# Reordering the software-pipelined attention stream of an adaLN block with attention and a mixture of experts

## The diff under test

The loops have two slots more (NT + 10), the order of the calls in the loop of each of the four engines is another, and the later operations have larger delays: the output projection goes from s - 5 to s - 6, the second norm from s - 6 to s - 7, the transpose of h2 from s - 6 to s - 8, the router from s - 7 to s - 9, the choice of experts up to s - 10. The waits of TensorE on the readers of v_bank and y_bank follow the new order. The operations themselves, their number, tiles and buffers are the same.

```diff
--- before.py
+++ after.py
@@ -546,36 +546,36 @@
                 if live(k, LAST):
                     copy_shared(0, m)
 
-            for s in range(NT + 8):
-                silu_fill(s - 3, 0)
-                silu_fill(s - 5, 3)
+            for s in range(NT + 10):
+                mask_q(s - 2)
+                copy_k(s - 2)
+                copy_oT(s - 5)
                 silu_qk(s - 1)
-                normalize_x2(s - 6)
+                normalize_x2(s - 7)
+                silu_fill(s - 4, 2)
+                copy_fill(s - 4, 2)
+                silu_fill(s - 4, 3)
+                gate_tanh(s - 2)
+                copy_fill(s - 4, 3)
+                copy_g1T(s - 1)
+                silu_fill(s - 6, 4)
+                copy_v(s - 2)
+                copy_fill(s - 6, 4)
+                first_norm(s)
+                copy_fill(s - 3, 0)
+                copy_o(s - 3)
+                silu_fill(s - 3, 1)
+                silu_fill(s - 6, 5)
+                copy_fill(s - 3, 1)
+                copy_fill(s - 8, 5)
                 copy_mod(s - 2, 0)
-                silu_fill(s - 4, 2)
-                copy_fill(s - 5, 3)
-                silu_fill(s - 5, 4)
-                copy_v(s - 2)
-                gate_tanh(s - 2)
-                first_norm(s)
-                copy_o(s - 3)
-                copy_fill(s - 4, 2)
                 copy_mod(s - 2, 1)
-                copy_g1T(s - 1)
-                copy_fill(s - 3, 0)
                 copy_mod(s - 2, 2)
                 copy_mod(s - 2, 3)
                 modulate(s)
                 square(s - 3)
-                silu_fill(s - 3, 1)
-                copy_fill(s - 5, 4)
-                silu_fill(s - 6, 5)
-                copy_fill(s - 6, 5)
-                copy_h2T(s - 6)
-                copy_fill(s - 3, 1)
-                mask_q(s - 1)
-                copy_k(s - 1)
-                copy_oT(s - 4)
+                copy_h2T(s - 8)
+                silu_fill(s - 2, 0)
 
             act.wait_ge(logits_done, NT)
             act.activation(shared_th[:, :], logits[:, :, E], ACT.Tanh, scale=0.5).then_inc(gate_th_done, 1)
@@ -704,22 +704,22 @@
                 if live(k, LAST):
                     shared_mult(0, m)
 
-            for s in range(NT + 8):
+            for s in range(NT + 10):
+                mult_fill(s - 4, 1)
+                mult_fill(s - 5, 3)
+                rstd(s - 6, 2)
+                decay_keys(s - 3)
+                mult_fill(s - 10, 4)
+                mult_fill(s - 10, 5)
+                rms_norm(s - 4)
                 rotate_sin(s - 1)
-                mult_fill(s - 8, 4)
-                scale_h2(s - 6)
-                shift_h2(s - 6)
-                rstd(s - 5, 2)
-                mult_fill(s - 8, 5)
-                mult_fill(s - 4, 1)
+                scale_h2(s - 7)
+                mult_fill(s - 4, 2)
                 rstd(s, 0)
+                shift_h2(s - 7)
                 rstd(s - 2, 1)
-                second_rstd(s - 5)
                 mult_fill(s - 3, 0)
-                mult_fill(s - 5, 3)
-                decay_keys(s - 2)
-                mult_fill(s - 4, 2)
-                rms_norm(s - 3)
+                second_rstd(s - 6)
 
             for q in range(1, EARLY):
                 for m in range(SM):
@@ -978,39 +978,39 @@
                     dve.tensor_scalar(before[:, :], iota_f[:, :], token_id[:, 0:1], None, ALU.is_gt).then_inc(before_done, 1)
                     dve.tensor_scalar(row_value[:, :], token_id[:, :], 1.0 / P, 1.0, ALU.mult, ALU.add).then_inc(before_done, 1)
 
-            for s in range(NT + 8):
+            for s in range(NT + 10):
+                statistics(s - 2, 1, [1, 2])
+                scale_wo(s - 7, 1)
+                mask_scores(s - 3, 0)
+                choice_onehot(s - 10)
                 statistics(s, 0, [0])
+                decay_queries(s - 2)
+                mask_scores(s - 3, 2)
                 update_state(s - 4)
+                choice_mask(s - 10)
                 statistics(s - 5, 2, [6, 7])
-                copy_choice(s - 8)
+                copy_fold(s - 2)
+                statistics(s - 2, 2, [3, 4, 5])
                 rotate_cos(s - 1)
-                choice_onehot(s - 8)
-                choice_mask(s - 8)
-                statistics(s - 2, 1, [1, 2])
                 scale_wo(s - 3, 0)
-                add_residual(s - 5)
+                add_residual(s - 6)
                 gate_rows(s - 4, 1)
-                statistics2(s - 5)
                 rotate_sum(s - 1)
-                statistics(s - 2, 2, [3, 4, 5])
-                aggregate2(s - 5)
-                copy_logits(s - 7)
+                statistics2(s - 6)
+                normalize_output(s - 4)
+                copy_logits(s - 9)
                 copy_mod_cols(s)
-                top_experts(s - 7)
+                aggregate2(s - 6)
+                top_experts(s - 9)
+                expert_index(s - 9)
+                gate_output(s - 3)
                 gate_rows(s - 2, 0)
+                copy_choice(s - 9)
+                route_tables(s - 9)
                 mask_state(s - 3)
-                gate_output(s - 3)
-                normalize_output(s - 4)
-                scale_wo(s - 5, 1)
+                mask_scores(s - 2, 3)
                 mean_square(s - 3)
-                route_tables(s - 7)
-                mask_scores(s - 2, 3)
-                mask_scores(s - 2, 0)
                 mask_scores(s - 2, 1)
-                copy_fold(s - 1)
-                mask_scores(s - 2, 2)
-                expert_index(s - 7)
-                decay_queries(s - 1)
 
             for b in range(B):
                 dve.wait_ge(h2_stored[b], 16 * NCH)
@@ -1205,7 +1205,7 @@
                 pe.wait_ge(hT_done, k + 1)
                 at_least(pe, state_new_done, min(k - 1, CARRIED))
                 if not live(k - 2, 0, CARRIED - 1):
-                    at_least(pe, th_done, k)
+                    at_least(pe, v_done, k)
                 for c in range(KC):
                     last = pe.matmul(v_bank[:, :], hT[k % B][:, c, :], w_vg[:, c, :], start=(c == 0), stop=(c == KC - 1))
                 last.then_inc(vg_ready, 1)
@@ -1273,7 +1273,7 @@
                     return
                 pe.wait_ge(k_dec_done, k + 1)
                 pe.wait_ge(v_done, k + 1)
-                at_least(pe, th_done, min(k + 2, NT))
+                at_least(pe, v_done, min(k + 2, NT))
                 if not live(k + 1):
                     at_least(pe, state_new_done, min(k, CARRIED))
                 for r in range(NR):
@@ -1285,11 +1285,11 @@
                 if not live(k):
                     return
                 pe.wait_ge(o_copied, k + 1)
-                at_least(pe, logits_done, k - 3)
-                if not live(k - 4):
-                    at_least(pe, x2_done, k - 1)
+                at_least(pe, logits_done, k - 5)
+                if not live(k - 6):
+                    at_least(pe, x2_done, k - 2)
                     at_least(pe, oT_done, k - 1)
-                    at_least(pe, h2T_done, k - 3)
+                    at_least(pe, h2T_done, k - 5)
                     at_least(pe, o_g_done, k)
                 for r in range(NR):
                     last = pe.transpose(y_bank[:, r * P:(r + 1) * P], oP[k % B][:, r, :], ident[:, :])
@@ -1299,11 +1299,11 @@
                 if not live(k):
                     return
                 pe.wait_ge(o_n_done, k + 1)
-                at_least(pe, h2T_done, k - 1)
-                if not live(k - 2):
+                at_least(pe, h2T_done, k - 3)
+                if not live(k - 4):
                     at_least(pe, o_g_done, min(k + 2, NT))
-                    at_least(pe, logits_done, k - 2)
-                    at_least(pe, x2_done, k)
+                    at_least(pe, logits_done, k - 4)
+                    at_least(pe, x2_done, k - 1)
                     at_least(pe, oT_done, k)
                 for c in range(KC):
                     last = pe.transpose(y_bank[:, c * P:(c + 1) * P],
@@ -1316,11 +1316,11 @@
                 pe.wait_ge(oT_done, k + 1)
                 if k < B:
                     pe.wait_ge(w_og_done, k + 1)
-                at_least(pe, oT_done, k + 1)
-                if not live(k):
-                    at_least(pe, h2T_done, k - 1)
-                    at_least(pe, o_g_done, min(k + 2, NT))
-                    at_least(pe, logits_done, k - 2)
+                at_least(pe, oT_done, min(k + 2, NT))
+                if not live(k + 1):
+                    at_least(pe, h2T_done, k - 2)
+                    at_least(pe, o_g_done, min(k + 3, NT))
+                    at_least(pe, logits_done, k - 3)
                     at_least(pe, x2_done, k)
                 for c in range(KC):
                     last = pe.matmul(y_bank[:, 0:D], oT[k % B][:, c, :], w_og[k % B][:, c, :], start=(c == 0), stop=(c == KC - 1))
@@ -1330,11 +1330,11 @@
                 if not live(k):
                     return
```

(60 more changed lines are left out.)

## What the kernel has to compute

```python
x = L0_attn_x                                    # (2, 1024, 256)
mod = (silu(L0_c) @ L0_wmod).reshape(2, 6, 1, -1)
sa, ca, ga, sb, cb, gb = (mod[:, i] for i in range(6))
ga, gb = (sign(g) * max(|g|, 0.25) for g in (ga, gb))
h = layernorm(x) * (1 + ca) + sa
# attention: 16 heads of 16, chunks of 128 rows, a decaying state S carried from chunk to chunk
q, k, v = rotate(silu(h @ Wq)), rotate(silu(h @ Wk)), h @ Wv
scores = einsum('bthd,bshd->bhts', qi, ki) * D
o = einsum('bhts,bshd->bthd', scores, vi) + einsum('bthd,bhde->bthe', qi * decay_q, S)
S = lam_C * S + einsum('bshd,bshe->bhde', ki * decay_k, vi)
o = group_rmsnorm(o * sigmoid(h @ Wg1 @ Wg2)) * norm_weight
x = x + ga * (o @ Wo)
h = layernorm(x) * (1 + cb) + sb
# FFN: router (top 4 of 16 experts), experts of width 176, and a shared expert of width 704
top_w, top_i = top_k(softmax(h @ gate_w.T), 4)
x = x + gb * (shared(h) * sigmoid(h @ shared_gate_vec.T) + sum_over_top(expert(h)))
```

## Where the time went without the edit

| what | value |
|---|---|
| time, median of 3 | 535.25 us (535.09 to 535.73) |
| the profiled execution: time, span | 535.01 us, 533.2 us |
| busy, PE / DVE / ACT / POOL | 494.5 / 305.1 / 209.2 / 326.5 us |
| busy from 40 to 60 us, PE / DVE / ACT / POOL | 18.44 / 19.54 / 10.75 / 15.62 us |
| busy from 80 to 120 us, PE / DVE / ACT / POOL | 40.00 / 37.38 / 23.13 / 32.81 us |
| busy from 160 to 190 us, PE / DVE / ACT / POOL | 27.02 / 18.08 / 11.44 / 17.81 us |
| busy from 190 to 210 us, PE / DVE / ACT / POOL | 15.14 / 9.91 / 6.69 / 8.88 us |

### Its profile

The page is one execution under the profiler, slowest core; times in us unless marked ns, Lnnn a source line. Parts: engine busy times, 40 slices in busy tenths (PEclk is TensorE's granted clock), DMA queues, the critical chain, the costliest instruction groups (busy, mean ns, idle before and its releaser), DMA issues.

```text
span 533.2 us, 9731 instructions
## 1 busy us (share of the span) xinstructions
PE 494.5 (93%) x2778; PEld 325.8 (61%) x2778; DVE 305.1 (57%) x882; ACT 209.2 (39%) x552; POOL 326.5 (61%) x342
## 2 busy tenths in 40 slices
PE   4998999999997987988999999999999999999936
PEld 3455666666665545645677777777777767546424
DVE  1489999998999346995122232222222222058996
ACT  2364665565654342243233333343343333330210
POOL 2336988787886562024477777777777777553350
PEclk9999999999999997999999999999999999999968
DMA  9991000000000005600233333233333333157451
GB/s 268 363 377 68 11 12 20 13 11 21 11 12 22 10 20 101 129 0 20 60 104 105 98 104 106 98 109 100 101 106 101 109 100 100 51 186 236 132 176 59
DMA packets 30070, 51.06 MB, mean 96 GB/s; under 512 B 6523, under 2 KB 21771, under 8 KB 29899
## 3 DMA queue, kind: packets, MB, share of 16 engines
q0 software_dynamic: 9888, 29.11, 17.4%
q1 hardware_dynamic: 18203, 18.73, 11.6%
q10 hardware_dynamic: 1936, 2.65, 1.6%
HBM read 35.93 MB, written 14.55 MB: 95 GB/s over the span
## 4 chain that ended last, share of the span: by engine, by line
PE 72%; DVE 14%; issue 5%; POOL 4%; DMA 3%; ACT 1%; SPq 0%; DVEq 0%; POOLq 0%
PE score_bank L1492 17%; PE score_bank L1375 8%; PE y_bank L1510 6%; PE o_bank L1510 6%; PE x_bank L1196 5%; PE v_bank L1210 4%; PE score_bank L1485 3%; DVE row_hot L1050 3%; PE o_bank L1265 2%; PE score_bank L1239 2%; PE y_bank L1326 2%; DVE blk_hot L1051 2%; PE o_bank L1442 2%; PE x_bank L1501 2%; PE v_bank L1501 1%
## 5 line engine op out<-in xcount | busy, mean ns | idle before, releaser
L1078 DVE TENSOR_TENSOR hid<-sg,score_bank 128x176 f32<-128x176 f32 x79 | 26.6, 337 | 154.2 <-ACT sg L592 154.2
L1492 PE MATMUL score_bank<-w_gu,xeT 128*128 x316 | 106.8, 460 | 0.7 <-ACT xeT L588 0.7
L734 POOL DMA_INDIRECT y_rows<-ys,choice_of x79 | 78.0, 987 | 30.0 <-issue 20.4
L729 POOL DMA_INDIRECT xg<-h_rows,token_of x79 | 76.8, 972 | 28.9 <-issue 23.2
L1375 PE MATMUL score_bank<-h2T,ws_gu 128*128 128x512 f32 x160 | 73.1, 598 | 1.7 <-issue 1.7
L1492 PEld LDWEIGHTS score_bank<-w_gu,xeT 128*128 128x128 f32 x316 | 53.8, 190 | 17.6 <-issue 0.9
L668 POOL TENSOR_TENSOR rms<-ss_eps,half_neg 128x16 f32<-128x16 f32 x16 | 46.6, 2910 | 20.4 <-DVE ss_eps L899 20.2
L701 POOL TENSOR_TENSOR s_hid<-s_silu,s_up 128x512 f32<-128x512 f32 (+1 forms) x24 | 28.5, 1195 | 42.2 <-ACT s_up L534 40.1
L1375 PEld LDWEIGHTS score_bank<-h2T,ws_gu 128*128 128x128 f32 x160 | 29.1, 190 | 31.4 <-issue 31.2
L592 ACT ACTIVATE sg<-score_bank 128x176 f32<-128x176 f32 x79 | 25.0, 317 | 57.9 <-PE score_bank L1492 57.9
L1510 PE MATMUL o_bank<-w_d,hidT 88*128 x160 | 41.2, 379 | 0.0
(11 more groups left out here) (191 smaller groups left out, 919.3 us busy)
## 6 DMA issues: line engine op xcount, KB each, us to landing
y<-y_rows POOLq DMA_DIRECT2D x16, 512.0 KB, 4.9
w_gu<-in_expert_gu SPq DMA_DIRECT2D x1, 5632.0 KB
w_d<-in_expert_d SPq DMA_DIRECT2D x1, 2816.0 KB
h_rows<-h SPq DMA_DIRECT2D x16, 128.0 KB, 1.7
out_rows<-result SPq DMA_DIRECT2D x16, 128.0 KB, 1.7
x_all<-in_x SPq DMA_DIRECT2D x2, 640.0 KB, 8.9
ws_gu<-in_shared_gu SPq DMA_DIRECT2D x2, 640.0 KB, 8.8
xg<-h_rows,token_of POOLq DMA_INDIRECT x79
```

Source lines behind the costliest of these rows:

```text
L729: pool.indirect_dma_start(xg[s % 4][:, :], None, h2_rows, bass.IndirectOffsetOnAxis(ap=token_of[:, s:s + 1], axis=0)).then_inc(gathered[s ...
L734: pool.indirect_dma_start(y_rows, bass.IndirectOffsetOnAxis(ap=choice_of[:, s:s + 1], axis=0), ys[s % 4][:, :], None).then_inc(y_stored[s ...
L1492: last = pe.matmul(bank[2 + (u + 1) % 2][:, 0:2 * I_E], xeT[(u + 1) % 2][:, k, :], w_gu_flat[:, bass.ds(e * (KC * 2 * I_E) + k * 2 * I_E, ...
```

## On the chip

Change in run time: +1.8%.

The changed kernel takes 545.39 us (median of 4, 543.44 to 548.19) against 535.17 us: ratio 1.0181, 95% interval 1.0147 to 1.0216, some 10 us. Its profiled execution took 543.44 us, the shortest of the four, with a span of 541.6 us against 533.2 us. The four executions also differ in the mean clock that was granted to TensorE: 543.44 us at 0.978, 544.82 and 545.97 us at 0.975, 548.19 us at 0.969.

A forecast was written before the change was run, and what follows sets the result against it. The prediction took TensorE alone to bound the steady part, with the period unchanged at 9.72 us. Drain +2.7, fill -2.2 and last tile +1.9 gave +2.4 us, taken as +1.8 for idle gaps: 537.0 us, between 533.3 and 540.5.

The forecast's parts named there:

- TensorE alone sets the period, and nobody waits for the others: the period stays at 9.72 us.: Steady part: TensorE busy 40.00 of 40 us, the other engines' new order not waited for, period unchanged at 9.72 us.
- 2.7 us of TensorE's work moves into the drain.: Drain: one more output projection, two more transposes of h2 and two more router products after the last tile's scores, +2.7 us.
- The fill gives 2.2 us back.: Fill: lighter by the work moved into the drain, expected to come back nearly whole, -2.2 us.
- The last projection comes 3.4 us later, as two more pieces stand ahead of it, and the tail behind it shortens by 1.5 us; TensorE's idle gaps take some of it up.: Drain, last tile: ten shared FFN pieces ahead of its output projection instead of eight, 3.4 - 1.5 = +1.9 us before the gaps.
- The forecast's +1.8 us: Whole kernel: predicted slowdown, the sum of +2.4 us lowered because some work should fill TensorE's idle gaps in the drain.
- 1.9 for the last tile: Drain: last tile's projection 3.4 us later, less 1.5 us for a shorter bare tail, +1.9 us.
- the 0.6 for the gaps: Drain: work expected to fill TensorE's idle gaps, lowering the sum from +2.4 to +1.8 us.

## Review

### Why the prediction was wrong

The prediction was 537.0 us, between 533.3 and 540.5; the kernel took 545.4. Slower was right, the size was not. The main cause of the outcome is the longer drain, the part of the stream after the last tile's q and k projection: with the larger delays alone, every engine's order kept, the kernel took 542.4 us, 1.33% more than before, of the 1.81% that the whole change costs. In the profiled executions the count of the masks, which ends the stream, started at 214.43 us instead of 206.43, and the rest of the kernel took the same time within 0.4 us. "Piece" below is a piece of the shared expert's first product, four matmuls; "round" is one transpose of h2 and the router product that follows it.

Point by point:

- *TensorE alone sets the period, and nobody waits for the others: the period stays at 9.72 us.* It did with the larger delays alone. With the new orders it was 9.93 us. TensorE's order in the steady part is the same (what moved besides are calls that only tile 0 or only the last tile makes), but VectorE's copy of the logits, which frees y_bank, now stands behind the rotation and the normalized output, and the sum of squares behind a mask of scores; this closes a loop through GpSimd's power of 2.90 us. Moving the two calls ahead of these gave 9.72 us again. The longer period cost 6 x 0.22 = 1.3 us. The step failed because that nobody waited was read from a trace of the old order; the slack of a new order has to be worked out anew.
- *2.7 us of TensorE's work moves into the drain.* Nearly right: from the first piece to the count, 33.0 us (173.39 to 206.43) became 40.4 us (174.01 to 214.43). Of these 7.4 us, 3.3 are neither waits nor half clock. They are put down to the 2.7 us, to short matmuls that no longer overlap their neighbours, and to one transpose of the normalized output that now stands behind the first piece.
- *The fill gives 2.2 us back.* With the larger delays alone the tenth q and k projection started 2.1 us earlier (92.70 for 94.78), 0.4 of them ahead of the second. In the changed kernel it started only 1.1 us earlier (93.68), since VectorE's statistics now stand ahead of the copy of the gate's weights, for which TensorE waits, and the second q and k projection started 1.8 us later (21.78 for 20.01).
- *The last projection comes 3.4 us later, as two more pieces stand ahead of it, and the tail behind it shortens by 1.5 us; TensorE's idle gaps take some of it up.* This step failed. The two pieces do stand ahead, but the projection started 8.1 us later (202.70 for 194.59), and from its start to the count it took 11.7 us for 11.8: the tail did not shorten. Instead of taking work up, the gaps grew: TensorE's waits between the first piece and the count rose from 4.9 to 7.1 us. Every transpose of h2 and every router product goes through one bank, so that a round is transpose, copy by ScalarE (0.77 us of waiting), product, copy by VectorE (0.42 us); with no piece between them a round takes 2.2 us for 1.0 us of matmuls. The change adds two. The 0.77 us are waited for data, the 0.42 us for the bank. The latter agrees with the Trainium skill, "PSUM — Partial Sum Buffer", section "PSUM bank collisions raise a hardware error": two engines must not access a bank's same partitions at once, and a semaphore is to keep them apart; no run here lets them collide, and the 0.42 us are the price that the trace shows. When the last tiles' h2 and router products went to two other, free banks, each transpose ahead of the product of its slot, the kernel with the larger delays stood at 1.0043 of the time before instead of 1.0133 (539.1 for 542.4 us), and its tail from the projection's start took 10.0 us. So half of its loss by the medians, two thirds by the ratios, were the waits of these rounds and what hangs on them. Banks and order were changed together there, and their shares are not known.
- *What was not in the sum at all: TensorE's clock.* After a wait of 2.95 us (1.65 before) the first piece ran mostly at half clock and took 3.36 us for 1.96, and the last router product 1.04 us for 0.60: 1.8 us of the 7.4. With the larger delays alone the same matmuls and the last rounds lost some 3.3 us so. Putting matmuls whose result nobody reads into the gaps of that kernel, at 0.86 us each, brought its ratio from 1.0133 (1.0116 to 1.0150) to 1.0077 (1.0055 to 1.0099), 3.0 us, or 1.6 us between the medians of 542.4 and 540.8 us: the half clock is a cause with a price of its own. In the changed kernel, matmuls in the gap before the first piece alone gave that piece its 1.96 us back, but the last rounds fell to half clock sooner, and 543.9 us is not clear of the changed kernel's 545.4. The changed kernel's spread of 4.8 us goes with the clock too, from 543.44 us at a mean granted clock of 0.978 to 548.19 at 0.969: its new order has a gap of 2.5 us at 19 to 21 us, where the kernel before has one of 1.2 us. That the clock falls behind that gap was seen with VectorE's two calls moved (0.87 from 22 to 35 us, behind 3.05 us), not in the changed kernel's own trace; for its longer executions it is inferred.

So of the 8.0 us in the trace: -1.1 fill, +1.3 period, +0.4 up to the first piece, +3.3 matmuls, +2.2 waits, +1.8 half clock, in sum 7.9. The forecast's +1.8 us in the same terms is -2.2 fill, +2.7 matmuls and +1.3 waits (1.9 for the last tile, less the 0.6 for the gaps), with nothing for period and clock. The largest miss is the clock (1.8 us), then fill and period (1.5 and 1.3), then waits and matmuls (0.9 and 0.6). Another 2 us lie between the profiled execution and the median, together with a lower clock.

Two tries to repair it missed and show that these terms are not independent. Moving three pieces behind the last projection of the kernel with the larger delays let that projection start 2.9 us earlier, but bared the waits ahead of it; TensorE fell to half clock, two of the moved pieces took 3.6 and 3.4 us, and the ratio went from 1.0133 to 1.0093 only, with intervals that overlap. In the changed kernel the same move cost another 4.7 us (550.1 us), of which 1.9 us stood in the fill of the profiled execution. Taking one slot of delay off the transpose of h2 in the changed kernel gave no time (546.2 us): the saved round became a wait of 1.54 us for h2 of the last tile.

Waits and clock can be told apart in part. With the other banks the half clock still cost 2.7 us of the drain by the lengths of its matmuls, against 3.3 us with the larger delays alone, while the count came 2.6 us earlier; so most of that gain is not the clock's. With the unread matmuls the count came 2.7 us earlier with every round at full clock, and a round still took 2.2 to 2.6 us. What stays open is whether the two gains add up, and how large each is in the time: 4.8 and 3.0 us by the ratios, 3.3 and 1.6 us by the medians, as the kernel before took 1.3 us more beside these two runs.

### What to carry to other kernels

With TensorE full in the steady part, as here, more slots of delay bought nothing there. They move work out of a fill that does not use TensorE fully anyway into a drain where little covers its waits; price the drain by its rounds through the shared bank (here 2.2 us each), not by the matmuls in them (1.0 us). Whether a deeper pipeline pays where the steady part is bound by waits, no run here shows. After any reordering look for loops over several engines' orders, and read the granted clock behind every gap of TensorE that has grown.

### What the runs showed of the hardware

- Behind a wait of 1.65 us the first piece ran at half clock, wholly or in part, in three of the traces (3.65, 2.71 and 3.41 us), while in the kernel before the same wait left it at 1.96 us. A wait of 2.95 us gave 3.36 and 3.60 us in two traces, and 1.96 us in another; one of 3.10 us gave 2.62 us. So the same wait before the same four matmuls can leave either clock.
- In the rounds of short transposes and products with waits of 0.42 and 0.77 us between them the clock fell: 2.2 us became 2.9 us (granted 0.50 from 210 to 215 us with the larger delays alone). One matmul of 0.86 us in each of the last three rounds, with two ahead of the first piece, held it. The Trainium skill, "TensorE: Matmul & The Clock Gate", section "What's actually happening", says that the clock goes between 1.2 and 2.4 GHz by how busy TensorE has been recently. The traces agree: the four matmuls of the first piece took 1.96 us at a granted clock of 1.00 (2.4 GHz) and 3.65 us at 0.52, nearly all of it at 1.2 GHz, and what preceded the fall were waits, what prevented it more matmuls.
- GpSimd's power on 128x16 elements takes 2.90 us, longer than any other operation of a tile, and stands in the loop that set the changed kernel's period.
